# A graph network in slots: rows loaded a slot earlier, dots and scores moved in VectorE's order, two aggregation tiles moved ahead of the last FFN block

**Trace summary.** One profiled execution on the slowest core, in us unless ns is written; L12 is line 12 of the kernel. 1 busy time (PEld: TensorE's weight loads), 2 busy tenths in 40 slices (PEclk: granted clock), 3 DMA queues, 4 the chain that ended last, 5 costly groups with the idle time before them and its releaser, 6 DMA issues.

```text
span 1684.9 us, 34698 instructions
## 1 busy us (share of the span) xinstructions
PE 1557.9 (92%) x10560; PEld 1411.2 (84%) x10560; DVE 1383.2 (82%) x3550; ACT 1210.2 (72%) x2095; POOL 1148.5 (68%) x1553
## 2 busy tenths in 40 slices
PE   3999999999999899999999999989999999999995
PEld 2888888888888888888888888878888888888885
DVE  6688878888888788887887888788888888888874
ACT  5677777777777677667777677667777777777753
POOL 3367767775676666665666566676777787877786
PEclk9899999999999999999999999999999999999998
DMA  6422242223221321122112211221122211221121
GB/s 209 157 88 76 76 137 89 76 85 129 89 76 60 107 86 51 51 69 83 51 52 80 72 51 51 97 80 64 51 82 81 90 64 65 87 101 63 64 64 51
DMA packets 72940, 137.13 MB, mean 81 GB/s; under 512 B 7216, under 2 KB 44976, under 8 KB 72752
## 3 DMA queue, kind: packets, MB, share of 16 engines
q1 hardware_dynamic: 72752, 134.90, 23.7%
HBM read 101.33 MB, written 33.55 MB: 80 GB/s over the span
## 4 chain that ended last, share of the span: by engine, by line
DVE 36%; PE 30%; issue 24%; POOL 4%; ACT 3%; DMA 1%; DVEq 1%; POOLq 0%; ACTq 0%; SPq 0%
PE ps_hid L771 10%; PE ps_acc L838 10%; DVE hid_lo L997 6%; PE ps_turn L785 5%; DVE dot_junk L900 5%; DVE h L981 4%; DVE dot_junk L903 3%; DVE score L916 3%; PE ps_turn L850 3%; DVE stats L958 3%; DVE mv L962 2%; POOL rstd L456 2%; ACT hid_hi L682 2%; DVE h L975 2%; DVE ps_acc L975 2%
## 5 line engine op out<-in xcount | busy, mean ns | idle before, releaser
L838 PE MATMUL ps_acc<-w_hi,hid_hi 128*128 128x256 f32 x1536 | 449.2, 292 | 66.4 <-DVE h L981 56.9
L838 PE MATMUL ps_acc<-w_hi,hid_lo 128*128 128x256 f32 x1536 | 434.3, 283 | 0.0
L838 PE MATMUL ps_acc<-w_lo,hid_hi 128*128 128x256 f32 x1536 | 434.3, 283 | 0.0
L675 ACT ACTIVATE hid<-ps_hid,b_col 128x512 f32<-128x512 f32 x384 | 263.1, 685 | 166.6 <-PE ps_hid L771 164.8
L838 PEld LDWEIGHTS ps_acc<-w_hi,hid_hi 128*128 128x128 f32 x1536 | 291.3, 190 | 81.2 <-DVE h L981 66.6
L771 PE MATMUL ps_hid<-ht_hi,w_hi 128*128 128x512 f32 x768 | 315.8, 411 | 0.0
L454 POOL TENSOR_TENSOR var<-mv,eps_t 128x2 f32<-128x2 f32 x224 | 70.1, 313 | 358.2 <-DVE mv L962 358.0
L771 PE MATMUL ps_hid<-ht_hi,w_lo 128*128 128x512 f32 x768 | 305.1, 397 | 0.0
L771 PE MATMUL ps_hid<-ht_lo,w_hi 128*128 128x512 f32 x768 | 304.6, 397 | 0.0
L997 DVE TENSOR_TENSOR hid_lo<-hid,hid_hi 128x512 fp32r<-128x512 f32 x288 | 263.3, 915 | 48.4 <-ACT hid_hi L682 48.1
L838 PEld LDWEIGHTS ps_acc<-w_lo,hid_hi 128*128 128x128 f32 x1536 | 292.1, 190 | 0.0
(11 more groups left out here) (75 smaller groups left out, 3497.3 us busy)
## 6 DMA issues: line engine op xcount, KB each, us to landing
adj_t<-in_adj SPq DMA_DIRECT2D x16, 1024.0 KB, 6.9
x_mid<-x_new SPq DMA_DIRECT2D x32, 512.0 KB, 3.0
no_edge<-masks SPq DMA_DIRECT2D x32, 512.0 KB, 4.7
x_t<-x_mid SPq DMA_DIRECT2D x32, 512.0 KB, 4.2
x_res<-x_mid SPq DMA_DIRECT2D x32, 512.0 KB, 5.2
x_t<-in_x SPq DMA_DIRECT2D x16, 512.0 KB, 6.3
masks<-no_edge SPq DMA_DIRECT2D x16, 512.0 KB, 3.0
x_res<-in_x SPq DMA_DIRECT2D x16, 512.0 KB, 7.3
```

Of the source, the lines that this page charges most:

```text
L675: nc.scalar.activation(hid[:, k % G_RING, :], ps_hid[k % F1_BANKS][:, :], ACT.Gelu, bias=b1_col[:, u.layer, k:k + 1]).then_inc(hid_set, st ...
L838: mm = nc.tensor.matmul(ps_acc[pair][:, half * D:(half + 1) * D], g[:, k, cols], w[:, k, :], start=(n == 0), stop=(n == len(terms) - 1))
```

**Old kernel.**

| | before |
|---|---|
| time, median of 3 | 1687.68 us |
| profiled execution: time, span | 1686.65 us, 1684.9 us |
| TensorE matmul busy | 1557.9 us (92%) |
| VectorE busy | 1383.2 us (82%) |
| ScalarE busy | 1210.2 us (72%) |
| GpSimd busy | 1148.5 us (68%) |
| mean granted TensorE clock | 0.989 |
| chain that ended last, by engine | VectorE 36%, TensorE 30%, issue 24% |
| VectorE waiting for ScalarE's high part of the turned probabilities | 114.3 us in 52 waits |
| VectorE waiting for ScalarE's high part of the turned h | 74.9 us in 49 waits |

**Task.**

```python
for l in range(3):
    si = x @ attn_w[l, :d]                       # "dots"
    sj = x @ attn_w[l, d:]
    scores = si[:, :, None] + sj[:, None, :] + attn_b[l]
    scores = where(scores >= 0, scores, 0.2 * scores)
    scores = where(mask, scores, -inf)
    attn = softmax(scores)
    agg = einsum('bij,bjd->bid', attn, x)        # "aggregation"
    h = layernorm(x + agg, g1[l], beta1[l])
    ff = gelu(h @ W1[l] + b1[l]) @ W2[l] + b2[l]
    x = layernorm(h + ff, g2[l], beta2[l])
```

**Change tried.**

- The rows x of a unit are held in two buffers in turn and loaded one slot earlier, and the mask's load is issued later in SyncE's order.
- VectorE does three of the four pairs of dots one slot earlier, at the slot's end, and the fourth behind FFN block 1.
- TensorE spreads s_j behind block 3, not 6. VectorE does the scores behind blocks 4 (two), 5 and 6, the shifts behind block 6.
- The third and fourth aggregation tile stand behind blocks 5 and 6, not both behind block 7.
- The softmax writes in place of the scores. GpSimd scales and shifts the first pair of rows of prev earlier, ScalarE does the leaky slope ahead of the split of x.

```diff
-AGG_AFTER = (2, 3, 7, 7)
+AGG_AFTER = (2, 3, 5, 6)
...
-        x_t = sb("x_t", [P, NT, D])
+        x_t = sb("x_t", [P, 2, NT, D])
...
-            for i in range(-2, L * B + 2):
-                slot(unit(i - 2), unit(i - 1), unit(i), unit(i + 1), unit(i + 2))
+            for i in range(-3, L * B + 2):
+                slot(unit(i - 2), unit(i - 1), unit(i), unit(i + 1), unit(i + 2), unit(i + 3))
...
+            def load_rows(u):
+
                 source, layer_before = source_of_x(u)
+                if u.has_before(2):
+                    sp.wait_ge(dotted, u.at - UNIT)
+                    sp.wait_ge(x_lo_set, u.at - UNIT)
+                load_x(x_t[:, u.parity], source, layer_before, x_in[u.parity])
...
# GpSimd
                 if u:
                     add_b2(u)
+                if prev:
+                    scale_rows(prev, 0)
...
                 if u:
                     hidden_lo(u, 1)
                 if prev:
-                    scale_rows(prev, 0)
+                    shift_rows(prev, 0)
                 if v:
                     rstd_of(v.at, 1, moments1, mv1, var1, rstd1, rstd1_set, 4)
-                if prev:
-                    shift_rows(prev, 0)
...
# ScalarE
-                    nc.scalar.activation(prob[:, t, :], score[:, t, :], ACT.Exp, bias=shift[:, t:t + 1],
+                    nc.scalar.activation(score[:, t, :], score[:, t, :], ACT.Exp, bias=shift[:, t:t + 1],
...
                 if w:
+                    leaky(w)
                     split_x(w)
-                    leaky(w)
...
# TensorE
-                    if w and k == 6:
+                    if w and k == 3:
                         spread_sj(w)
...
# VectorE
-                    if w and k in (1, 2):
-                        dots(w, 2 * k - 2)
-                        dots(w, 2 * k - 1)
+                    if w and k == 1:
+                        dots(w, NT - 1)
...
-                    if w and FT - NT <= k < FT - 1:
-                        scores(w, k - (FT - NT))
+                    if w and k == 4:
+                        scores(w, 0)
+                        scores(w, 1)
+                    if w and k == 5:
+                        scores(w, 2)
+                    if w and k == 6:
+                        scores(w, 3)
+                        shifts(w)
                 if v:
                     residual1(v, 1)
                     moments(v.at, 1, y1_set, y1_row, stats1, mv1, moments1)
-                if w:
-                    scores(w, NT - 1)
-                    shifts(w)
...
+                if n:
+                    for t in range(NT - 1):
+                        dots(n, t)
```

More of the change, by code:

```diff
@@ L59, in has_before, with loads_of_parity @@
         return self.at >= n * UNIT
+    def loads_of_parity(self):
+        return self.at // (2 * UNIT) + 1
     def first_of_layer(self):
@@ L132, in gnn_program @@
         score = sb("score", [P, NT, N])
-        prob = sb("prob", [P, NT, N])
         denom = sb("denom", [P, NT])
@@ L185, in gnn_program @@
         adj_in = sem("adj_in")
-        x_in = sem("x_in")
+        x_in = [sem("x_in_even"), sem("x_in_odd")]
         x_res_in = sem("x_res_in")
@@ L307, in load_x, with load_mask @@
                     sp.wait_ge(stored, layer_before)
-                    sp.dma_start(tile[:, :, :].rearrange("p t d -> p (t d)"), source).then_inc(signal, 16)
+                    sp.dma_start(tile.rearrange("p t d -> p (t d)"), source).then_inc(signal, 16)
                 else:
-                    sp.dma_start(tile[:, :, :], source).then_inc(signal, 16)
-            def load_prepare(u):
+                    sp.dma_start(tile, source).then_inc(signal, 16)
+            def load_rows(u):
                 source, layer_before = source_of_x(u)
+                if u.has_before(2):
+                    sp.wait_ge(dotted, u.at - UNIT)
+                    sp.wait_ge(x_lo_set, u.at - UNIT)
+                load_x(x_t[:, u.parity], source, layer_before, x_in[u.parity])
+            def load_mask(u):
                 at = u.at
@@ L316, in load_prepare @@
                     adj_source = node_rows(adj_rows, u.graph16 * (N // UNIT))
-                    if u.is_first():
-                        load_x(x_t, source, layer_before, x_in)
                     if u.has_before():
@@ L330, in load_prepare @@
                         .then_inc(masked, 16)
[L331 to L335, removed]
             def store_mask(u):
@@ L350, in load_residual @@
                     sp.wait_ge(y1_set, at)
-                load_x(x_res, source, layer_before, x_res_in)
+                load_x(x_res[:, :, :], source, layer_before, x_res_in)
             def load_first(u):
@@ L394, in _ @@
             sp.dma_start(attn_b_bc[:, :], attn_b.partition_broadcast(P)).then_inc(attn_in[0], 16)
-            load_prepare(Unit(0, 0, 0, B))
+            load_rows(Unit(0, 0, 0, B))
+            load_mask(Unit(0, 0, 0, B))
             load_weights(0)
@@ L399, in _, with slot @@
                 sp.dma_start(b1_col[:, :, :], b1.rearrange("l (k p) -> p l k", p=P)).then_inc(b1_in, 16)
-            def slot(old, prev, u, v, w):
+            def slot(old, prev, u, v, w, n):
                 if v and v.first_of_layer() and v.layer > 0:
                     load_weights(2 * v.layer + 1)
-                if w and not w.is_first():
-                    load_prepare(w)
+                if n and not n.is_first():
+                    load_rows(n)
                 if v:
@@ L415, in slot @@
                     store_mask(w)
+                if n and not n.is_first():
+                    load_mask(n)
                 if prev and last(prev):
@@ L447, in split_x @@
                 pool.wait_ge(x_hi_set, u.at + UNIT)
-                tt(x_lo[:, :, :], x_t[:, :, :], x_hi[:, :, :], ALU.subtract).then_inc(x_lo_set, UNIT)
+                tt(x_lo[:, :, :], x_t[:, u.parity], x_hi[:, :, :], ALU.subtract).then_inc(x_lo_set, UNIT)
             def rstd_of(u_at, pair, moments, mv, var, rstd, signal, of):
@@ L632, in exps @@
                 if u.has_before():
-                    act.wait_ge(turned, u.at)
                     act.wait_ge(recip_set, u.at)
@@ L637, in exps @@
                     act.wait_ge(leaked, u.at + steps(t + 1, NT))
-                    nc.scalar.activation(prob[:, t, :], score[:, t, :], ACT.Exp, bias=shift[:, t:t + 1],
+                    nc.scalar.activation(score[:, t, :], score[:, t, :], ACT.Exp, bias=shift[:, t:t + 1],
                                          accum_out=denom[:, t:t + 1]).then_inc(prob_set, steps(1, NT))
             def split_x(u):
-                act.wait_ge(x_in, u.at + UNIT)
+                act.wait_ge(x_in[u.parity], u.loads_of_parity() * UNIT)
                 if u.has_before():
                     act.wait_ge(agg_done, u.at)
-                nc.scalar.activation(x_hi[:, :, :], x_t[:, :, :], ACT.Copy).then_inc(x_hi_set, UNIT)
+                nc.scalar.activation(x_hi[:, :, :], x_t[:, u.parity], ACT.Copy).then_inc(x_hi_set, UNIT)
             def prob_hi(u, jt):
@@ L785, in turn_prob @@
                     mm = nc.tensor.transpose(ps_turn[jt % 2][:, it * P:(it + 1) * P],
-                                             prob[:, it, jt * P:(jt + 1) * P], ident[:, :])
+                                             score[:, it, jt * P:(jt + 1) * P], ident[:, :])
                 mm.then_inc(turned, steps(1, NT))
@@ L893, in dots @@
                         dve.wait_ge(attn_in[u.layer], 16 if u.layer else 32)
-                    dve.wait_ge(x_in, u.at + UNIT)
+                    dve.wait_ge(x_in[u.parity], u.loads_of_parity() * UNIT)
                     if u.has_before():
@@ L899, in dots @@
                     dve.wait_ge(dotted, u.at + steps(2 * t - 2, 2 * NT))
-                v_.tensor_tensor_reduce(dot_junk[:, 2 * t % 4, :], x_t[:, t, :], attn_w_bc[:, u.layer, 0, :],
+                v_.tensor_tensor_reduce(dot_junk[:, 2 * t % 4, :], x_t[:, u.parity, t, :], attn_w_bc[:, u.layer, 0, :],
                                         1.0, attn_b_bc[:, u.layer:u.layer + 1], ALU.mult, ALU.add,
                                         s_i[:, t:t + 1]).then_inc(dotted, steps(1, 2 * NT))
-                v_.tensor_tensor_reduce(dot_junk[:, (2 * t + 1) % 4, :], x_t[:, t, :], attn_w_bc[:, u.layer, 1, :],
+                v_.tensor_tensor_reduce(dot_junk[:, (2 * t + 1) % 4, :], x_t[:, u.parity, t, :], attn_w_bc[:, u.layer, 1, :],
                                         1.0, 0.0, ALU.mult, ALU.add,
@@ L912, in scores @@
                         dve.wait_ge(masked, u.at + UNIT)
-                        dve.wait_ge(prob_set, u.at)
+                        dve.wait_ge(turned, u.at)
                 if u.is_first():
@@ L1052, in slot @@
                     third_norm(prev, 1)
-                if not u and not w:
+                if not u and not w and not n:
                     return
```

**Outcome.** The kernel now needs 8.1% more time.

The changed kernel takes 1824.12 us (1821.11 to 1827.27, 4 runs) against 1687.6 us (4 runs): a ratio of 1.0809, 95% interval 1.0786 to 1.0832, 136.5 us more. Its profiled execution has a span of 1825.5 us at a mean granted TensorE clock of 0.986 (before 1684.9 us at 0.989). TensorE's matmuls are busy 1583.3 us (87% of the span, before 92%), VectorE 1331.7 us (73%, before 82%), GpSimd 1062.5 us (58%, before 68%). Every engine has a lower share: what grew is waiting.

A forecast was written before the change was run, and what follows sets the result against it. The bound was TensorE's wait for h before its third w2 block. Per slot 2.8 + 3.7 - 4.86 = 1.6 us later, over 46 slots 74 us, taken as 70: 1758 us, 1700 to 1800 in 8 cases of 10.

The forecast's parts named there:

- the forecast 70: Whole kernel: 46 slots, each 1.6 us later, make 74 us, nearly all on the path; 70 us taken as the loss.
- One term: ScalarE's last gelu (block 7): two aggregations now run before it, one costing 1.39 us, so it comes 2.8 us later per slot.
- The second pair of residuals: VectorE, after the last gelu: rounding, low parts 6 and 7, fourth score and shifts put its start about 3.7 us later, not 4.86.
- forecast 1.6: Lateness of h before TensorE's third w2 block, per slot: 2.8 + 3.7 - 4.86 = 1.6 us.
- The waits for unready low parts: TensorE's first w2 block meets low parts 6 and 7 unready; this overlaps the wait for h, with no separate size.
- that the tail behind this pair of h stays the same: After the third w2 block's wait: no further delay counted, only 1.6 us per slot for the first two tiles of h.
- that the dots at the slot's edge only fill VectorE's wait for ScalarE: Slot's edge: six of the eight dots move to where VectorE was waiting for ScalarE; no cost counted in any of 46 slots.
- that clearing VectorE's backlog is worth 1.2 us a slot: Last gelu to second residuals: moving six dots and three scores clears VectorE's backlog, cutting 4.86 us to about 3.7.
- The opposite case: Third w2 block: VectorE's backlog alone holds the residual, so the 56.9 us wait vanishes, 1631 us; faster by over 0.2%: 0.15.

**Why the prediction was right on the direction and wrong on the size.**

The prediction said slower, 1758 us in a range of 1700 to 1800; it was 1824.12. The loss of 136.5 us is twice the forecast 70. In what follows, the high part of a tile is what ScalarE rounds it to, the low part what VectorE then subtracts, and h is the result of the first norm, made in two pairs of tiles.

**What held.** One term held in mechanism and size: two aggregation tiles of 1.39 us ahead of the last hidden block were to put the last gelu 2.8 us later in the slot, and it came 2.79 us later. The second pair of residuals, from which the first finished pair of h is made, was to start 3.7 us after that gelu; it started 3.83 us after it. From there to that pair of h 4.80 us were to stay, and stayed: 848.49 - 843.69. So this pair came 2.79 + 3.83 - 4.86 = 1.8 us later, forecast 1.6. The waits for unready low parts were to overlap the wait for h: they grew from 8.1 to 71.3 us, while the wait for h before the third w2 block stayed at 54.6 us (56.9 before).

**The step that failed: that the tail behind this pair of h stays the same, so that 1.6 us a slot is all.** The prediction followed only the two tiles of h that the third w2 block waits for. TensorE turns all four before the fourth block, and in the first two layers the other two came another 1.2 us later: 4.36 us after the first pair, before 3.17. The cause is GpSimd's new order, which the prediction left out of the sum. Scale and shift of the first pair of rows were done earlier, so GpSimd began its split of x 2.9 us behind the end of its work for that norm, not 4.7 as before, and this single instruction of 2.57 us ran while VectorE made the last tiles. They took 3.00 us in place of 1.83. With GpSimd's order of before put back alone they took 1.84 us, and the slots of the first two layers fell from 36.4 to 35.3 us. On rows of this case VectorE stands still until a GpSimd instruction ends that started first, when both read two tiles from SBUF: a dot of 0.48 us that began 0.11 us after a split of 2.37 us took 2.54 us. The Trainium skill says the same (SBUF — State Buffer, "SBUF: two separate sides"): a VectorE instruction with two SBUF inputs and a GpSimd instruction that reads SBUF contend for a shared pair of ports, whichever starts first gets it for the whole instruction, and the other fully blocks. The trace agrees, by that dot.

**A second failed step: that the dots at the slot's edge only fill VectorE's wait for ScalarE, in all 46 slots alike.** In the first two layers this holds (a wait of 0.24 us was left before the low part of the probabilities, 2.49 before). In the third layer VectorE also does the moments of the last norm there, which left a wait of 1.54 us in the kernel before, and the six dots need 2.33 us; besides, GpSimd's split is under way when the first dot starts, which took 1.87 us for 0.48. So the low parts of the probabilities began 5.4 us after the start of the slot, before 3.4, and TensorE waited 24.2 us for them against 2.9 over the whole span. With aggregation tiles, GpSimd's order and the fourth score put back, the third layer's slots stood at 39.5 us; with the dots and the spread of s_j put back too, at 33.8 us, and the whole at 1681.81 us. Part of these 5.7 us is TensorE's clock (an estimate of 1.4 us, from 0.54 granted in the 3 us after its wait), which did not fall in the whole change (0.99 in the third layer). That the spread has no part in it was not tried by itself.

**A third: that clearing VectorE's backlog is worth 1.2 us a slot.** That 3.83 us met the forecast 3.7 is luck as far as its cause goes. The fall from 4.86 came from the two tiles that delay the gelu, not from the moved work: in the kernel before with nothing but the aggregation tiles moved it already was 3.45 us, and in the changed kernel with these tiles put back it was 5.61 us, more than before. What the dots left became 3.75 us of idle time before ScalarE's high part 3, and the fourth score with the shifts, put between low parts 6 and 7, stood in the way where it had filled a wait for GpSimd. Put back alone, they brought the residual to 2.68 us after the gelu and the slots of the first two layers to 35.2 us.

**The main cause of the measured outcome.** In the first two layers, 88.5 us of the loss, h comes later by three reorderings of about equal weight: the aggregation tiles ahead of block 7, GpSimd's earlier scale and shift, the fourth score and shifts between low parts 6 and 7. Undone together they bring these layers from 546.8 + 586.1 to 500.4 + 539.5 us, 93.0 us, and so to the level of before (501.8 + 542.6); one by one 31.8, 33.2 and 36.5 us. In the third layer, 45.8 us of the loss, the dots at the slot's edge, too long for the wait that they were to fill and held up by GpSimd's split, come on top of the aggregation tiles: undone with the three others already undone, dots and spread gave 63 us back, the clock's share among it; the tiles undone alone gave 25.0 us back in this layer. Over all layers the aggregation tiles are the largest of the three edits that were undone alone (56 us), but not the cause of most of the loss. How much of the loss the dots alone make up in the changed kernel was not tried.

The opposite case, that without the backlog h is ready when TensorE comes (1631 us), did not occur in any run: with the aggregation tiles put back and everything else of the change kept the kernel took 1767.74 us.

**What to carry to other kernels.**

Follow a moved chain to its last consumer, not to the first that waits: here two tiles of h were priced to 0.2 us and the two behind them, forgotten, cost another 1.2 us a slot. When work is taken from an engine's queue, look up what it would wait for next (here ScalarE's high part of block 3, which turned the freed time into 3.75 us of idling), and leave work in place that fills a wait of its own. Measure the gap that work is moved into in every stage, not in one: the dots found 2.49 us in the second layer and 1.54 in the third. And when GpSimd's order changes, lay its long instructions over VectorE's critical ones: finishing early moved a 2.57 us instruction onto the path.

**What was not expected of the hardware.**

How completely VectorE stops: an instruction of 0.48 us took 2.54 us, and two of h together 3.00, because a GpSimd split of 2.37 to 2.57 us had begun just before. Reading one operand from PSUM is another matter: while GpSimd worked on x_new, the pair of h that is made from rows in PSUM took 0.87 us from 847.62 on, and the next two instructions, on rows in SBUF alone, took 1.52 us from 848.40 on.

Also, waiting can cost twice: in the third layer with the tiles, GpSimd's order and the score put back, TensorE stood 4.44 us for the low part of the probabilities and then ran 3 us at a granted clock of 0.54; with the whole change, where it stood 1.81 us, the clock stayed at 1.00.
